# Two-layer cross-attention: three weight splits moved inside the first tile's stage, and a narrower wait ahead of PE's first step

## What was changed

The high and low splits of `wo`, `w1` and `w2` go from the end of the opening to places between the query groups, value rows and maxima of the first tile. The orders by which engines count each other's progress (`PRE_ACT`, `PRE_DVE`) follow. PE waits for `v1r`, the last of the layer 1 values, in place of `w23`, ahead of its first step; since `v1r` is now last in VectorE's order, it implies the weights too. No arithmetic is changed.

```diff
 PRE_ACT = Steps(nums("ch{}", C) + by_chunks("wk") + ...
-                + by_chunks("wv") + ["kh3", "small_q", "small_o", "k1h0", "k1h1"] + nums("ve{}", B) + by_chunks("wo", "w1", "w2"))
+                + by_chunks("wv") + ["kh3", "small_q", "small_o", "k1h0", "k1h1"] + by_chunks("wo") + ["ve0", "ve1"] + by_chunks("w1") + ["ve2"] + by_chunks("w2") + ["ve3"])
 PRE_DVE = Steps(...
-                + ["vr", "v1", "v1r0", "v1r"] + by_chunks("wo", "w1", "w2"))
+                + by_chunks("wo", "w1", "w2") + ["vr", "v1", "v1r0", "v1r"])
 # ScalarE
             q_hi(0, 0)
             q_hi(0, 1)
+            weight_hi("wo")
             value_rows(0)
             value_rows(1)
+            weight_hi("w1")
             q_hi(0, 2)
             value_rows(2)
+            weight_hi("w2")
             q_hi(0, 3)
             value_rows(3)
             store_values()
             neg_max(0)
             store_values1()
             store_keys1()
-            for n in ("wo", "w1", "w2"):
-                weight_hi(n)
 # VectorE
             q_lo(0, 0)
             q_lo(0, 1)
+            weight_lo("wo")
             maxima(0, 0)
...
             maxima(0, 7)
+            weight_lo("w1")
             q_lo(0, 2)
             maxima(0, 8)
...
             maxima(0, 15)
+            weight_lo("w2")
             q_lo(0, 3)
             maxima(0, 16)
...
             maxima(0, 31)
-            for n in ("wo", "w1", "w2"):
-                weight_lo(n)
             dve.wait_ge(late_in, 48)
             dve.wait_ge(values1_out, 16 * (B + 1))
             step(1, 0, None)
 # PE
             max_transpose(0)
-            dve_done("w23")
+            dve_done("v1r")
             act_done(f"ve{B - 1}")
             step(1, 0, None)
```

## The computation

```python
# layer 0: 16 heads of 32
q_norm, c_norm = rmsnorm(x, g_q), rmsnorm(ctx, g_c)
Q, K, V = q_norm @ Wq, c_norm @ Wk, c_norm @ Wv
attn = softmax(Q K^T * 32**-0.5 + mask)
x = rmsnorm(x + (attn @ V) @ Wo, g_out)
# layer 1: 8 heads of 16, same context
X = x + softmax((x @ W_q)(ctx @ W_k)^T / 4) (ctx @ W_v) @ W_o
out = relu(X @ w1.T + b1) @ w2.T + b2 + X
```

## The kernel as it stood

| what | before |
|---|---|
| time, median of 3 runs (lowest to highest) | 1507.36 us (1506.51 to 1510.23) |
| time of the profiled execution, and its span | 1514.83 us, 1513.1 us |
| PE, PEld busy | 1402.1 us (93%), 560.5 us (37%) |
| VectorE, ScalarE, GpSimd busy | 1024.8, 655.7, 302.4 us |
| last query group of tile 0 (`q_hi(0, 3)`) on ScalarE | at 79.90 us |
| store of the values issued by ScalarE | at 83.21 us |
| first transfer of the stacked queries | issued at 88.42 us |
| granted PE clock, 85 to 90 us / 93 to 120 us / 128 to 140 us | 1.00 / 0.50 / 1.00 |

### Its profile

The page is one execution under the profiler, slowest core; times in us unless marked ns, Lnnn a source line. Parts: engine busy times, 40 slices in busy tenths (PEclk is TensorE's granted clock), DMA queues, the critical chain, the costliest instruction groups (busy, mean ns, idle before and its releaser), DMA issues.

```text
span 1513.1 us, 25640 instructions
## 1 busy us (share of the span) xinstructions
PE 1402.1 (93%) x7861; PEld 560.5 (37%) x7861; DVE 1024.8 (68%) x1961; ACT 655.7 (43%) x1301; POOL 302.4 (20%) x303
## 2 busy tenths in 40 slices
PE   5658699999999999999999999999999999998967
PEld 3222234434343434343343434343443434342322
DVE  6644468686867677686868676776868686766534
ACT  5233252635454453535354544525363535425221
POOL 5002121222212121222221121212222211211101
PEclk9868799999999999999999999999999999999959
DMA  9860404123060504032140505041331405030000
GB/s 300 160 178 1 126 12 125 40 71 97 2 176 23 153 11 139 24 107 61 52 130 17 153 11 153 11 129 39 104 83 39 130 7 153 11 95 14 26 13 28
DMA packets 95105, 121.19 MB, mean 80 GB/s; under 512 B 18529, under 2 KB 55905, under 8 KB 95073
## 3 DMA queue, kind: packets, MB, share of 16 engines
q1 hardware_dynamic: 91056, 117.78, 27.8%
q10 hardware_dynamic: 4016, 3.01, 0.6%
HBM read 66.67 MB, written 22.22 MB: 59 GB/s over the span
## 4 chain that ended last, share of the span: by engine, by line
PE 74%; DVE 12%; issue 5%; ACT 5%; DMA 1%; SPq 1%; ACTq 0%; POOL 0%; DVEq 0%
PE pair L1445 42%; PE pair L1537 4%; PE pair L1591 4%; PE pair L1575 3%; PE pair L1579 3%; PE pair L1561 3%; PE pair L1625 2%; DVE XH L1151 2%; PE pair L1658 2%; DVE mx L1049 2%; PE pair L1662 2%; PE pair L1608 2%; PE pair L1642 1%; ACT Pr L757 1%; DVE XT L1146 1%
## 5 line engine op out<-in xcount | busy, mean ns | idle before, releaser
L1445 PE MATMUL pair<-XH,W 128*128 128x512 f16 x1536 | 360.0, 379 | 2.1 <-DVE XH L1151 1.6
L1049 DVE TENSOR_REDUCE mx<-pair 128x2 f32<-128x308 f32 x512 | 227.1, 470 | 113.7 <-PE pair L1537 112.5
L1445 PEld LDWEIGHTS pair<-XH,W 128*128 128x128 f16 x1536 | 148.8, 98 | 161.0 <-DVE XH L1157 3.6
L1445 PE MATMUL pair<-AT,WQ 128*128 128x512 f16 x768 | 198.7, 388 | 7.0 <-DVE WQ L984 6.6
L1445 PE MATMUL pair<-WO,AO 128*128 128x512 f16 x768 | 187.1, 381 | 4.1 <-POOL AO L631 4.1
L749 ACT ACTIVATE Pr<-pair 128x512 f32<-128x512 f32 x256 | 143.6, 605 | 74.0 <-PE pair L1561 72.4
L631 POOL TENSOR_TENSOR AO<-ybuf,AO 128x512 f16<-128x512 f32 x64 | 87.0, 1370 | 337.0 <-ACT AO L763 337.0
L1114 DVE TENSOR_REDUCE mx<-pair 128x2 f32<-128x308 f32 x256 | 116.5, 476 | 50.2 <-PE pair L1625 49.0
L1537 PE MATMUL pair<-img,Qs 128*128 128x308 f16 x512 | 127.2, 300 | 13.6 <-DVE mx L1049 10.6
L635 POOL TENSOR_TENSOR ry<-msy,mhalf 128x1 f32<-128x1 f32 x64 | 42.4, 670 | 420.2 <-DVE msy L1090 420.2
L796 ACT ACTIVATE Pr<-pair 128x512 f32<-128x512 f32 x160 | 88.5, 595 | 75.9 <-PE pair L1647 68.2
(11 more groups left out here) (167 smaller groups left out, 1921.2 us busy)
## 6 DMA issues: line engine op xcount, KB each, us to landing
Qst<-Qs SPq DMA_DIRECT2D x192, 128.0 KB, 9.8
xin<-x SPq DMA_DIRECT2D x16, 1024.0 KB, 7.9
xt_in<-xt SPq DMA_DIRECT2D x16, 1024.0 KB, 10.4
xres<-x SPq DMA_DIRECT2D x16, 1024.0 KB, 5.5
out<-outb SPq DMA_DIRECT2D x64, 256.0 KB, 2.0
Q1st<-Q1s SPq DMA_DIRECT2D x192, 32.0 KB, 1.8
img<-stacks_d SPq DMA_DIRECT2D x12, 154.0 KB, 9.8
values_d<-Pr ACTq DMA_DIRECT2D x1, 1344.0 KB, 5.0
```

The lines of the kernel that those rows point to most:

```text
L1049: dve.tensor_reduce(mx[:, s, 4 * m + 2 * half:4 * m + 2 * half + 2], ring_f[bank_f(f"m{n}")][:, 0:UNIT].rearrange("p (h k) -> p h k", h=2) ...
L1445: ins = pe.matmul(dst, lhs(p, c), rhs(q, c), start=c == 0 and n == 0, stop=c == chunks - 1 and n == len(PASSES) - 1)
```

## Timing with the edit

Change in run time: -0.49%.

| | before | changed |
|---|---|---|
| median of 9 runs each | 1508.93 us (1506.51 to 1511.31) | 1501.24 us (1499.03 to 1506.22) |
| ratio, 95% interval | | 0.9951, 0.9938 to 0.9964 |
| profiled execution: time, span | 1514.83, 1513.1 us | 1502.24, 1500.5 us |
| VectorE, ScalarE busy | 1024.8, 655.7 us | 1023.6, 655.4 us |

The change is faster by 0.49% (0.36% to 0.62%), or 5.4 to 9.4 us of 1508.93. No engine does less: the same work ends sooner. The two profiled spans lie 12.6 us apart, more than the medians do: the profiled execution of the kernel before, 1514.83 us, is slower than any of its nine timed ones (at most 1511.31).

What follows compares the result with a forecast made beforehand. The prediction took ScalarE's in-order queue of 12 splits at the first tile's end to delay the first step; with nothing added for work inside the stage, 1507.4 - 6.2 = 1501.2 us, in 1497.5 to 1506.5.

Steps and rivals of the forecast that it cites:

- a drop of 6.2 from 1507.4: Whole run: removing 6.25 us of ScalarE splits at the first tile's end takes 1507.4 us to 1501.2.
- ScalarE's queue: End of first tile's stage: 12 ScalarE splits leave, so squares and, from the second score pair, everything moves 6.25 us.
- PE's earlier start: First pipelined step: PE's first two rest scores can go at about 102.2 us; nothing is counted twice for this.
- the tight one: Inside the first tile's stage: W2, issued at 62.60 us, lands at about 81.2; WO and W1 cost nothing.
- the last query group: First tile's stage: ScalarE and VectorE take it 5 us after W2 lands, near 86 us, ahead of 88.4.
- the strongest case against the change: First tile's stage: later W2 holds both queues, half-clock stretch grows, giving 1513 us; chance of slower 0.06.
- The store of the values: First tile's stage: the store moves 4 us later, into the W2 transfers, with about 3 us to spare.
- the half-clock stretch at the end of the opening: PE's clock at 0.50 from 93 to about 125 us moves with the work, leaving 3 us of doubt either way.

## Review

### Why the prediction came true, and where a step of it was off

The profiles of all kernels, cut at the negation of the first tile's maxima (N1), the first exponential of the first step (E) and the negation of the second tile's maxima (N2), in us. The last column is how long PE's granted clock stayed at 0.50 behind E:

| kernel | start to N1 | N1 to E | E to N2 | N2 to end | half clock behind E |
|---|---|---|---|---|---|
| before | 98.6 | 12.74 | 65.66 | 1336.1 | 15.7 |
| before, again | 99.7 | 12.78 | 62.32 | 1335.4 | 8.4 |
| before, PE's wait narrowed alone | 95.8 | 12.73 | 65.64 | 1332.9 | 15.7 |
| before, 24 matmuls put into PE's pause | 95.9 | 12.86 | 65.65 | 1332.8 | 15.7 |
| changed | 96.1 | 6.71 | 62.23 | 1335.4 | 8.3 |
| changed, again | 96.6 | 6.72 | 62.34 | 1332.5 | 8.4 |
| changed, VectorE's splits back at the end | 98.9 | 6.75 | 62.06 | 1335.5 | 8.0 |
| before, 12 more ScalarE copies at the end | 97.4 | 19.12 | 64.17 | 1332.0 | 13.2 |

**The main cause: 12 splits on ScalarE stood between the last maxima of the first tile and the first exponential, and they left that place.** They ran from 102.65 to 108.90 us, 6.25 us; N1 to E shrank from 12.74 to 6.71 us. The other 0.22 us is mostly the longer start of the next operation: 0.25 us from the last transfer issue to the first square, where it had been 0.05 to the first split. Putting 12 copies more into the same queue lengthened the same stretch by 6.38 us and the time by 5.3 to 13.1 us. The Trainium skill, "PSUM — Partial Sum Buffer", section "Engine vs sequencer instructions", says "ScalarE/VectorE/GpSimdE queues are strict FIFO"; the trace agrees, as the exponentials were ready to go and stood behind splits that they did not need: with the splits left at the end and PE waiting for the last of the layer 1 values only (`v1r`), PE had its first scores out by 100.8 us, and the first exponential came at 108.53.

**The total came out closer than the mechanism earned.** The time fell from 1508.93 to 1501.24 us (ratio 0.9951, 0.9938 to 0.9964); forecast were 1501.2 us, from a drop of 6.2 from 1507.4. That the two agree to 0.1 us is luck: the kernel before measured 1.5 us more in nine runs than in the three that the forecast started from, and the drop was 7.7 us. Against 28 further runs of the kernel before, at 1507.75 us, the changed kernel took 1501.20, 6.6 us less.

**PE's wait and VectorE's splits gave nothing.** The forecast put the gain on ScalarE's queue and counted nothing for PE's earlier start. That held: PE's narrower wait alone left the time where it was (0.9997, 0.9981 to 1.0014), and with VectorE's splits and PE's full wait back at the end the kernel still took 1501.54 us (0.9955, 0.9939 to 0.9972). The profile of before named VectorE's last split as what ended PE's 12.11 us of idling. That was true of that wait, and not of the time: behind it stood a second one, on ScalarE, that ended 0.67 us later. VectorE's splits, which subtract ScalarE's high parts, had also waited for ScalarE themselves (5.90 us of idling ahead of the first):

```profile
103.31 2.50 DVE L984 SCALAR_TENSOR_TENSOR WO<-AO,WO 128x512 f16<-128x512 f32 x4 [5.90 <-ACT WO L678]
```

**What was put inside the stage cost nothing that shows.** The forecast called W2 the tight one, landing at 81.2 us; its splits began at 81.05 us, and in two more profiles with ScalarE's splits inside at 76.32 and 79.09. The next maxima began at 85.74 us, with no wait for the last query group, done at 84.8. So the strongest case against the change, 1513 us from a stage held up by W2, did not occur. The start to N1 took 96.1 and 96.6 us with the splits inside, and 95.8, 95.9 and 97.4 us in three kernels without them, all at a granted clock of 0.97 to 1.00 between 60 and 80 us; at 0.83 it took 98.9 us with ScalarE's splits inside, and 98.6 and 99.7 without. The forecast had the last query group near 86 us, 1 to 2 us too late: ScalarE took it at 83.14 us and VectorE from 84.12 to 84.8. The forecast added VectorE's four splits behind ScalarE's, while they ran 0.66 us behind them, side by side. The store of the values, forecast 4 us later, was issued at 84.33, only 1.1 us later than in the profile of before, whose opening was slower. Against a kernel with the old opening at full clock, which issued it at 80.40, it was 3.9 us later; in the second profile of the changed kernel, where W2 landed sooner, 0.8 us.

**The clock is the step that was off.** The forecast let the half-clock stretch at the end of the opening move with the work, give or take 3 us. Between the two first profiles it did not: it went from 34.1 to 20.5 us, and of these 13.6 us only 6.0 are the shorter gap; it also ended 7.4 us sooner behind E. E to N2 became 3.4 us shorter, and with 2.5 us in the opening and 0.7 near the end the profiled spans came to lie 12.6 us apart. The last column and the one of E to N2 go together in all eight profiles: about 15.7 us of half clock with 65.6 to 65.7 us, 13.2 with 64.17, 8.0 to 8.4 with 62.1 to 62.3. The unchanged kernel profiled again had the short form (8.4 us of half clock), and between that profile and the changed kernel's the stretch did move with the work. They are 9.7 us apart: 6.1 us in the gap, 3.5 in the opening, 0.1 and 0.0 in the rest. So some 3.3 us of E to N2 are what one execution of the same kernel differs from another by; the start and the tail also differ by up to 4 us (95.8 to 99.7, and 1332.0 to 1336.1), in kernels with the change and without. The Trainium skill, "TensorE: Matmul & The Clock Gate", Part 1, "What's actually happening", says of the cold start that "it's run-variable"; no row here counts the cold start, but these show such a variation behind a pause inside the run.

**How much the change gives through the clock stays open, within narrow bounds.** All three profiles with ScalarE's splits inside have the short form, and of the four without the change and without added ScalarE work one has it. Beyond the 6.0 us of the gap the medians leave 1.7 and 0.5 us, and the intervals at most 3.4. The mean granted clock that every execution has on record narrows this. Span times twice what is missing to a clock of 1.00 estimates its time at half clock: on average 104.5 us over 28 executions of the kernel before, and 98.7 and 95.3 us over the 9 and 10 of the changed kernel, which is 5.8 to 9.2 us less, each average being uncertain by 1 to 2 us. The shorter gap, itself at half clock, accounts for 6.0 of it, so about 0 to 3 us are left; at about half a us of time for each (3.3 us for 7.3 us in the two profiles of before) that is 0 to 1.6 us. In the other direction, the kernel with 12 more ScalarE copies was at half clock for some 11 us longer, 6.4 of them its longer gap. Filling part of PE's pause with 24 matmuls changed nothing (0.9994, 0.9980 to 1.0007), but PE still idled 4.7 us behind them, so it does not decide this.

### What to carry to other kernels

Look past the wait that a profile names in front of the busiest engine: ask which engine would make it wait next if that wait were gone, and move the work out of that engine's in-order queue, into its idle time in the stage before. Here only ScalarE's 6.25 us of splits counted; VectorE's 12 splits could stay or go. For a change of half a per cent, cut two profiles at common points before pricing it, and profile each kernel twice: of 12.6 us between two executions only 6.0 us are shown to be the change.

### What the runs showed of the hardware

Without any change to the code, the stretch from the first exponential to the next tile's maxima took 62.32 us in one execution, with PE's granted clock at 0.50 for its first 8.4 us, and 65.66 us in another, with 15.7 us of it; two kernels with the same start had 95.8 and 98.6 us of opening, at a clock of 1.00 or 0.83 between 60 and 80 us. From 118 to 124 us PE was recorded busy for all 6.00 us at a clock of 0.50 in one profile of the kernel before, and at 0.77 in the other. 24 matmuls of 128x512 float16 at the start of PE's pause raised the clock to full 4.8 us after the first of them; it stayed there for 6.9 us and fell again 3.9 us after the last of them, while PE idled. No time was gained. The landing of one 1 MB transfer under load, as the idle time of its reader shows, varied between 76.3 and 81.1 us across three executions.
